# Second modulation in four strips, first transposes between columns, x1 as a product of its gate: one AdaLN block on eight cores

## The chip, the cores and the metric

The kernel runs on the 8 cores of one Trainium2 chip. Each core computes 128 of the 1024 rows of the output; all cores load all of x and all weights. The time is the device time of the slowest core in microseconds. Times in a row are counted from the first instruction of the profiled execution on core 0, its slowest core.

## The reference

One transformer block with adaptive layer norm and a mixture of experts, all float32:

```python
mod = (silu(c) @ wmod).reshape(1, 6, 1, -1)
sa, ca, ga, sb, cb, gb = (mod[:, i] for i in range(6))
ga, gb = sign(ga) * max(|ga|, 0.25), sign(gb) * max(|gb|, 0.25)
h = layernorm(x) * (1 + ca) + sa
x = x + ga * attention(h)       # 1024 rows, 16 heads of 16, 4 key/value groups
h = layernorm(x) * (1 + cb) + sb
x = x + gb * moe(h)             # 8 experts, top 2, 256 -> 2*256 -> 256
```

The width is 256. `sa, ca` are the first modulation, `sb, cb` the second, `ga, gb` the gates.

## The kernel before

Everything is written per engine, in an order fixed by hand; the engines meet by semaphores. A width of 256 is two chunks of 128 (`C` is 2), 1024 rows are eight tiles (`KT`). PSUM has eight banks, `ps[:, bank, :]`.

**Start.** TensorE makes the first modulation's four columns (`columns`, L824: weights of 128x128 against a vector, so that the result lies along partitions), transposes the normalised tiles (L858), and projects keys, values and queries (L868, L892). `keep_warm` (L830) multiplies a tile of ones into an unused bank. VectorE copies the columns out (L612, L613); ScalarE modulates chunk 0 (L416) and VectorE chunk 1 (L593), half of the rows (512) at a time.

**Attention.** There are four units `u`, one for each key/value group of four heads. For the softmax TensorE first makes scores of each head in two halves for the maximum only (`head_scores`, L925, into banks 0 to 2 in turn); VectorE reduces each half (L667) and splits the maximum of a unit into two parts (L699 to L704), TensorE transposes them into the queries ("shift", L944) and ScalarE copies them out (L464). Then come eight score steps of a unit (`unit_scores`, L957, banks 3 to 5; the exponential is ScalarE's L473), the weighting of the values (`values`, L973, 16 matmuls with 32 columns each, of which four lie side by side in four strips of partitions), the head rows ("norm", L981; VectorE divides by the sum, L676 and L678) and the transpose of two units' result ("attnT", L986). The steps "shift", "norm" and "attnT" all write bank 7. They share one counter: `MISC` lists them in the order of the program, and each waits until all before it in that list have been copied out (`misc_free_before`).

The table `BETWEEN` sets the order on TensorE: for each unit (and for unit 0 in two parts) eight tuples, one for each score step, of what is issued behind it. TensorE always issues the next score step first. ScalarE goes through the same table for its copies of "shift": each comes behind the exponential of its place. VectorE's order stands in its own code: it takes the maxima head by head, and normalises unit 0 behind both maxima of head 13 (L719).

The second modulation's four columns are made in the same way as the first's: two in front of the first maxima (L907), two in the first place of the table ("scale", L1001).

**Tail.** Behind the last values come the last head's rows, the output projection (L999), the residual in PSUM, the layer norm of x1 (L509, L734 to L738), its transposes (L1071), the second modulation (L515 and L741), the router (L1079), and the experts: gate and up in three products of rounded parts (L1094, L1095, L1099), the activation, its transpose (L1108) and the down product (L1117), which adds all experts in bank 0. At the end VectorE multiplies by the gate (L814) and adds x1 (L817), and SyncE stores. GpSimd makes the lower parts of the expert weights (L366) through most of the attention.

## Time and profile before

| | |
|---|---|
| runs | 92.61, 94.28, 92.58 us; median 92.61 |
| profiled execution | 92.59 us; span 90.8 on core 0, 89.9 to 90.8 on all |
| TensorE matmul, weight load | busy 93%, 78% of the span |
| VectorE, ScalarE, GpSimd | 67%, 52%, 47% |
| granted TensorE clock | 1.0 on core 0 |
| L830 (warm-up), L473 (exponentials), L667 (maxima) | 17.0, 18.6, 20.4 us busy |
| values blocks L973, score steps L957, score halves L925 | 8.4, 13.9, 11.5 us busy |

A busy share counts warm-up passes too, so TensorE's 93% is no measure of useful work; the chain of waits says what the end hung on, and the idle time in square brackets of a timeline row says whom an engine waited for. A float32 matmul is two records (two passes), one of rounded parts (fp32r) one.

### The profile page before, as it was taken

Reading aid. Unit: us, or ns where it says so; the run is one execution under the profiler, and the core shown is the slowest. Engines: PE = TensorE matmul, PEld = TensorE weight load, DVE = VectorE, ACT = ScalarE, POOL = GpSimd, SP = SyncE. Lnnn points to the kernel's source line nnn. Section 1 sums busy time; section 2 is a strip of 40 time slices with the busy share of each in tenths; the row PEclk is TensorE's granted clock in tenths of the full one; section 3 lists DMA queues with packets and bytes.
Section 4 is the critical chain, followed back from the end, with each engine's and each line's share of the span. In section 5 each row is a group of like instructions: output and inputs, shape, how many; then the busy total and the mean of one; then the engine's idle time right before and its main releaser. Section 6 shows DMA issues by size and latency. Waiting matters only on the chain.

```text
span 90.8 us, 1967 instructions; the slowest of 8 cores (89.9 to 90.8 us)
## 1 busy us (share of the span) xinstructions
PE 84.6 (93%) x701; PEld 70.6 (78%) x701; DVE 61.1 (67%) x167; ACT 46.9 (52%) x108; POOL 43.1 (47%) x46
## 2 busy tenths in 40 slices
PE   5999999999997999999999999999999999999960
PEld 5999999979985987677676658777988777788840
DVE  0560677596898899969978896774584994338030
ACT  5000223564686899988659988511315514446300
POOL 7940321300059988999999899897100000000000
PEclk9999999999999999999999999999999999999999
DMA  1589998998899700798000000000000000000001
GB/s 45 124 60 169 373 284 255 344 374 285 307 350 267 274 11 4 253 321 325 32 0 0 0 7 0 0 4 7 0 0 0 0 0 0 0 4 0 0 7 58
DMA packets 2650, 10.32 MB, mean 114 GB/s; under 512 B 440, under 2 KB 704, under 8 KB 1744
## 3 DMA queue, kind: packets, MB, share of 16 engines
q1 hardware_dynamic: 2640, 10.18, 37.2%
q8 instruction: 6, 0.10, 0.4%
q14 instruction: 4, 0.03, 0.1%
HBM read 10.05 MB, written 0.13 MB: 112 GB/s over the span
## 4 chain that ended last, share of the span: by engine, by line
PE 80%; ACT 8%; DVE 8%; issue 2%; DVEq 0%
PE ps L830 16%; PE ps L973 9%; PE ps L957 8%; PE ps L1117 8%; PE ps L925 5%; PE ps L868 5%; PE ps L1094 4%; PE ps L1095 4%; PE ps L1099 4%; DVE neg_half L667 4%; PE ps L824 3%; ACT probs L473 3%; PE ps L1063 2%; PE ps L1108 2%; PE ps L944 2%; ACT gu_high L487 2%
## 5 line engine op out<-in xcount | busy, mean ns | idle before, releaser
L667 DVE TENSOR_REDUCE neg_half<-ps 128x1 f32<-128x512 f32 x32 | 20.4, 685 | 2.5 <-PE ps L925 2.4
L473 ACT ACTIVATE probs<-ps 128x512 f32<-128x512 f32 (+1 forms) x40 | 18.6, 526 | 2.9 <-PE ps L957 2.5
L830 PE MATMUL ps<-warm 128*128 128x128 f32 x108 | 17.0, 317 | 1.0 <-DVE warm L597 1.0
L830 PEld LDWEIGHTS ps<-warm 128*128 128x128 f32 x108 | 15.9, 230 | 1.1 <-DVE warm L597 1.0
L957 PE MATMUL ps<-queries,keys 128*128 128x512 f32 (+1 forms) x40 | 13.9, 410 | 0.4 <-ACT probs L473 0.4
L925 PE MATMUL ps<-keys,queries 128*128 128x512 f32 x32 | 11.5, 423 | 0.0
L366 POOL TENSOR_TENSOR queries<-early,gu_high 128x512 fp32r<-128x512 f32 x8 | 11.1, 1409 | 0.7 <-DVE gu_high L689 0.7
L957 PEld LDWEIGHTS ps<-queries,keys 128*128 128x128 f32 x40 | 7.3, 190 | 3.7 <-ACT probs L473 1.9
L973 PE MATMUL ps<-probs,v_op 128*32 128x128 f32 x256 | 8.4, 275 | 0.0
L689 DVE CAST gu_high<-early 128x512 fp32r<-128x512 f32 x8 | 8.3, 1086 | 0.0
L324 POOL TENSOR_TENSOR rstd<-var_eps,minus_half 128x2 f32<-128x2 f32 (+1 forms) x5 | 3.7, 735 | 9.4 <-DVE var_eps L569 9.4
L973 PEld LDWEIGHTS ps<-probs,v_op 128*32 128x32 f32 x256 | 6.6, 110 | 1.6 <-issue 0.8
L409 ACT ACTIVATE early<-x_sb,minus_mean,rstd 128x256 f32<-128x256 f32 x4 | 2.4, 600 | 9.1 <-DVE minus_mean L586 9.1
L790 DVE SCALAR_TENSOR_TENSOR probs<-probs,ps 128x256 f32<-128x256 f32 x8 | 3.3, 418 | 5.4 <-ACT probs L530 5.4
L537 ACT COPY probs<-ps 128x256 f32<-128x256 f32 x8 | 3.0, 372 | 7.8 <-PE ps L1108 7.7
L925 PEld LDWEIGHTS ps<-keys,queries 128*128 128x128 f32 x32 | 5.8, 188 | 0.8 <-issue 0.2
L1094 PE MATMUL ps<-gu_high,keys 128*128 128x512 f32 x16 | 6.4, 400 | 0.0
L366 POOL TENSOR_TENSOR gu_low_own<-gu_first,gu_high 128x512 fp32r<-128x512 f32 x4 | 5.1, 1284 | 0.7 <-ACT gu_high L487 0.6
L562 DVE BATCH_NORM_STATS2 stats<-x_sb 128x6 f32<-128x256 f32 x8 | 3.0, 414 | 3.2 <-DMA x_sb<-in_x 3.2
L1099 PE MATMUL ps<-gu_high,keys 128*128 128x512 f32 x16 | 5.0, 394 | 0.0
L334 POOL TENSOR_SCALAR b_gu_raw<-b_gu_raw 40x256 f32<-40x256 f32 x1 | 0.9, 854 | 8.8 <-PE ps L925 8.8
L525 ACT ACTIVATE probs<-ps 128x256 f32<-128x256 f32 x8 | 3.1, 388 | 3.0 <-PE ps L1099 3.0
(141 smaller groups left out, 163.5 us busy)
## 6 DMA issues: line engine op xcount, KB each, us to landing
early<-in_wgu SPq DMA_DIRECT2D x3, 1024.0 KB, 7.1
x_sb<-in_x SPq DMA_DIRECT2D x4, 256.0 KB, 8.3
w_mod_b<-in_wmod_b SPq DMA_DIRECT2D x1, 1024.0 KB, 11.1
gu_first<-in_wgu SPq DMA_DIRECT2D x1, 1024.0 KB, 13.3
w_mod_b<-in_wdown SPq DMA_DIRECT2D x1, 1024.0 KB, 6.5
gu_first<-in_wdown SPq DMA_DIRECT2D x1, 1024.0 KB, 8.0
w_mod_a<-in_wmod_a SPq DMA_DIRECT2D x1, 512.0 KB, 8.7
w_qkv<-in_wqkv SPq DMA_DIRECT2D x1, 384.0 KB, 8.3
```

The lines of the kernel that those rows point to most:

```text
L366: nc.gpsimd.tensor_tensor(gu_low[e][:, c, :], w_gu[e // 2][:, e % 2, c, :], gu_high[:, e, c, :].bitcast(F32), ALU.subtract).then_inc(gu_lo, 1)
L473: nc.scalar.activation(probs[:, quad % PROB_BUFS, kt % 4, cols], ps[:, MAX_BANKS + n % SCORE_BANKS, cols], ACT.Exp, scale=1.0 / HD).then_i ...
L667: nc.vector.tensor_reduce(neg_half[:, n, half:half + 1], ps[:, at % MAX_BANKS, :], AXIS_X, ALU.max, negate=True).then_inc(max_done, 1)
L689: nc.vector.tensor_copy(gu_high[:, e, c, :], w_gu[e // 2][:, e % 2, c, :]).then_inc(gu_hi_dve, 1)
L830: nc.tensor.matmul(ps[:, bank, 0:P], warm[:, :], warm[:, :], start=True, stop=True)
L868: last = nc.tensor.matmul(ps[:, 4 + half, at:at + 2 * KV], hT[:, c, t * P:(t + 1) * P], w_qkv[:, c, D:QKV], start=(c == 0), stop=(c == C - 1))
L925: nc.tensor.matmul(ps[:, at % MAX_BANKS, :], q_max[:, g, i, :], k_op[:, g // 2, half * BLK:(half + 1) * BLK], start=True, stop=True).then_ ...
L957: nc.tensor.matmul(ps[:, MAX_BANKS + n % SCORE_BANKS, cols], k_op[:, u // 2, kt * P:(kt + 1) * P], q_exp[:, u, heads, :].rearrange("p i t ...
L973: last = nc.tensor.matmul(ps[i * VW:(i + 1) * VW, 6, 0:P], v_op[:, kt, u, :], probs[:, quad % PROB_BUFS, j, i * P:(i + 1) * P], start=(kt ...
L1094: nc.tensor.matmul(ps[:, bank, :], h2_high[:, c, :], gu_high[:, e, c, :], start=False, stop=False)
L1099: last = nc.tensor.matmul(ps[:, bank, :], h2_low[:, c, :], gu_high[:, e, c, :], start=False, stop=(c == C - 1))
L1117: last = nc.tensor.matmul(ps[:, 0, 0:D], actT[:, e % 2, c, :], w_down(e)[:, c, :], start=False, stop=(e == EXPERTS - 1 and c == IC - 1))
```

## The change

- The four columns of the second modulation are no longer made as columns. In the tail, in place of four warm-up matmuls, eight matmuls of 32 columns put them as rows into four strips of bank 2 (`modulation_strips`); ScalarE copies the bank, TensorE transposes it (`modulation_columns`), VectorE takes shift and scale out of it. "scale" leaves the table.
- w_mod_b is therefore read until then, and the transfer of `wdown` that takes its buffer comes behind the other one and behind the strips.
- Table: head 9 goes before shift 1; in unit 1 norm 0 goes before head 13, and shift 2 behind it, ahead of values 2; shift 3 goes behind values 3; norm 2 and the residual stand together.
- Start: each tile's two transposes follow one of the four columns, instead of a warm-up matmul. ScalarE takes the first columns out and modulates both chunks of the first half in four pieces of 256; the second half is in pieces of 256 too, chunk 1 on VectorE.
- x1 divided by the gate goes into bank 0 as the first product, so that the last multiplication by the gate gives the whole result. It takes a reciprocal and a product on VectorE; four of the warm-up matmuls ahead of the router and the last addition go. The sixth bias product of the experts moves behind the fifth expert.

The order on TensorE in unit 1 before, from the step behind head 12's scores (`waits` names the semaphores):

```order
L957 MATMUL ps<-queries,keys 128x512 [waits exp_done]
L944 MATMUL ps<-first_sb,qx 128x128 [waits shift_lo,shift_hi,misc_free]
L944 MATMUL ps<-first_sb,qx 128x128 x3
L925 MATMUL ps<-keys,queries 128x512 [waits q_ready,max_done,k_ready_act,k_ready_dve] x2
L981 MATMUL ps<-first_sb,attn_raw 128x128 [waits attn_evac,misc_free]
L957 MATMUL ps<-queries,keys 128x512 [waits exp_done] x2
L925 MATMUL ps<-keys,queries 128x512 [waits q_ready,max_done,k_ready_act,k_ready_dve] x2
L973 MATMUL ps<-probs,v_op 32x128 [waits attn_evac,exp_done]
```

and now (L963 is the score step, L987 norm, L931 the halves for the maxima, L950 shift, L979 values):

```order
L963 MATMUL ps<-queries,keys 128x512 [waits exp_done]
L987 MATMUL ps<-first_sb,attn_raw 128x128 [waits attn_evac,misc_free]
L931 MATMUL ps<-keys,queries 128x512 [waits q_ready,max_done,k_ready_act,k_ready_dve] x2
L963 MATMUL ps<-queries,keys 128x512 [waits exp_done] x2
L950 MATMUL ps<-first_sb,qx 128x128 [waits shift_lo,shift_hi,misc_free]
L950 MATMUL ps<-first_sb,qx 128x128 x3
L979 MATMUL ps<-probs,v_op 32x128 [waits attn_evac,exp_done]
L979 MATMUL ps<-probs,v_op 32x128 x15
L931 MATMUL ps<-keys,queries 128x512 [waits q_ready,max_done,k_ready_act,k_ready_dve] x2
```

Norm 0 now stands ahead of shift 2 in the counter's list, and head 14's scores (the last row) stand behind the values block.

The order on ScalarE now, from the last two exponentials of unit 1 to the fifth of unit 2 (L491 exponential, L482 copy of a shift, L499 copy of a unit's result):

```order
L491 ACTIVATE probs<-ps 128x512 [waits score_full]
L491 ACTIVATE probs<-ps 128x512 [waits pv_done,score_full]
L491 ACTIVATE probs<-ps 128x512 [waits score_full] x2
L482 CAST queries<-ps 128x512 [waits misc_full]
L491 ACTIVATE probs<-ps 128x512 [waits score_full]
L499 COPY attn_raw<-ps 128x128 [waits pv_done]
L491 ACTIVATE probs<-ps 128x512 [waits pv_done,score_full]
```

Before, the copy of shift 3 stood behind the fifth exponential of unit 2 and behind the copy of unit 1's result; it now stands behind the third.

The tail on TensorE now, from the output projection's first half to its second (L1005; L987 and L992 are the last head's rows, L1012 the strips, L1018 their transpose):

```order
L1005 MATMUL ps<-w_out,attnT 128x256 [waits misc_free,wout_gated,max_done]
L987 MATMUL ps<-first_sb,attn_raw 128x128 [waits attn_evac,misc_free]
L1012 MATMUL ps<-w_mod_b,silu_rep 32x128 [waits max_done]
L1012 MATMUL ps<-w_mod_b,silu_rep 32x128 x7
L992 MATMUL ps<-first_sb,attn 128x128 [waits misc_free]
L1018 MATMUL ps<-first_sb,mod_b_rows 128x128 [waits mod_b_copied]
L1005 MATMUL ps<-w_out,attnT 128x256 [waits misc_free]
```

Before, four warm-up matmuls stood in the place of the strips and one in the place of L1018.

The core of the diff:

```diff
@@ -45,13 +45,13 @@
 BETWEEN = {
-    (0, 0): ((("scale",),), (("head", 4),), (("gate", 0, 1),), (("head", 5),), (("shift", 0, 1), ("gate", 1, 0)), (),
+    (0, 0): ((), (("head", 4),), (("gate", 0, 1),), (("head", 5),), (("shift", 0, 1), ("gate", 1, 0)), (),
              (("head", 6),), (("gate", 1, 1),)),
-    (0, 1): ((("head", 7),), (), (), (("head", 8),), (), (("shift", 1, 1), ("head", 9)), (("values", 0),), (("head", 10),)),
-    (1, 1): ((), (), (("head", 11), ("values", 1)), (("head", 12),), (("shift", 2, 1), ("head", 13), ("norm", 0)), (),
-             (("head", 14), ("values", 2)), ()),
-    (2, 1): ((("head", 15),), (), (("values", 3),), (), (("shift", 3, 1),), (), (("norm", 1), ("values", 4)), ()),
-    (3, 1): ((), (), (("values", 5),), (("residual",),), (("norm", 2),), (), (("attnT", 0), ("values", 6)), ()),
+    (0, 1): ((("head", 7),), (), (), (("head", 8),), (("head", 9),), (), (("shift", 1, 1), ("values", 0),), (("head", 10),)),
+    (1, 1): ((), (), (("head", 11), ("values", 1)), (("head", 12),), (("norm", 0), ("head", 13)), (),
+             (("shift", 2, 1), ("values", 2), ("head", 14)), ()),
+    (2, 1): ((("head", 15),), (), (("values", 3), ("shift", 3, 1)), (), (), (), (("norm", 1), ("values", 4)), ()),
+    (3, 1): ((), (), (("values", 5),), (), (("residual",), ("norm", 2),), (), (("attnT", 0), ("values", 6)), ()),
 }
 LOW_ROW = 32
 GU_BANKS = (3, 4, 5, 6, 1, 2)
...
@@ -292,10 +297,11 @@
                     sp.wait_ge(kx_full, SLOTS * HALVES)
                 sp.dma_start(w_gu[i], wgu[:, 2 * i:2 * i + 2, :, :]).then_inc(gu_in[i], 16)
             n = EXPERTS // 2
-            for i in range(2):
+            for i in (1, 0):
                 if i == 0:
                     sp.wait_ge(gates_full, 2 * C)
+                    sp.wait_ge(mod_b_full, 1)
                 else:
                     sp.wait_ge(gu_lo, 2 * C)
...
@@ -410,11 +416,20 @@
                                      bias=minus_mean[:, t:t + 1]).then_inc(xn_act, 1)
-            def modulate(half):
+            def modulation_columns():
+                act.wait_ge(mod_a_full, 1)
+                act.wait_ge(warm_ready, 1)
+                nc.scalar.copy(shift_a[:, :], ps[:, 7, 0:C]).then_inc(mod_a_ready, 1)
+                nc.scalar.activation(scale_a[:, :], ps[:, 7, C:2 * C], ACT.Identity, bias=warm[:, 0:1]).then_inc(mod_a_ready, 1)
+
+            def modulate(tp, chunks):
+
                 act.wait_ge(mod_a_ready, 2)
-                act.wait_ge(xT_full, half + 1)
-                nc.scalar.activation(hT[:, 0, half * BLK:(half + 1) * BLK], ps[:, 2 * half, :], ACT.Identity,
-                                     scale=scale_a[:, 0:1], bias=shift_a[:, 0:1]).then_inc(hT_act, 1)
+                act.wait_ge(xT_full, tp // 2 + 1)
+                at = (tp % 2) * 2 * P
+                for c in chunks:
+                    nc.scalar.activation(hT[:, c, tp * 2 * P:(tp + 1) * 2 * P], ps[:, 2 * (tp // 2) + c, at:at + 2 * P],
+                                         ACT.Identity, scale=scale_a[:, c:c + 1], bias=shift_a[:, c:c + 1]).then_inc(hT_act, 1)
             def key_high(half):
...
@@ -441,11 +456,14 @@
             normalise(0)
             normalise(1)
-            modulate(0)
+            modulation_columns()
+            modulate(0, (0, 1))
+            modulate(1, (0, 1))
             normalise(2)
             normalise(3)
             key_high(0)
-            modulate(1)
+            modulate(2, (0,))
+            modulate(3, (0,))
             act.wait_ge(q_zero, 1)
             act.wait_ge(qf_ready, 1)
             for g in range(G):
...
@@ -713,13 +728,12 @@
                     split_shift(1, 0, 0)
                 if n % HPG == HPG - 1:
                     split_shift(n // HPG + 2, n // HPG, 1)
-                if n == HPG - 1:
-                    dve.wait_ge(misc_full, misc_count(("scale",)))
-                    nc.vector.tensor_scalar(scale_b[:, :], ps[:, 7, 0:C], 1.0, None, ALU.add).then_inc(misc_free, 1)
                 if n == 3 * HPG + 1:
                     normalise_heads(0)
             for i in HIGH_AT_DVE[0]:
                 gu_high_part(i)
+            dve.wait_ge(gates_ready, 1)
+            nc.vector.reciprocal(inverse_gate[:, :], gates[:, 1, :]).then_inc(inverse_ready, 1)
             for u in range(1, G - 1):
                 normalise_heads(u)
                 if u == G - 2:
...
@@ -728,6 +742,9 @@
                     gu_high_part(i)
             normalise_heads(3)
             attention_columns(1)
+            dve.wait_ge(mod_b_full, 2)
+            nc.vector.tensor_copy(shift_b[:, :], ps[:, 2, 0:2 * VW:VW]).then_inc(mod_b_ready, 1)
+            nc.vector.tensor_scalar(scale_b[:, :], ps[:, 2, 2 * VW:4 * VW:VW], 1.0, None, ALU.add).then_inc(mod_b_ready, 1)
             dve.wait_ge(proj_full, 1)
...
@@ -736,7 +753,9 @@
             dve.wait_ge(rstd_ready, PAIRS + 1)
             dve.wait_ge(x1_ready, 1)
             normalise(KT, x1[:, :], x1n[:, :])
-            dve.wait_ge(mod_b_ready, 1)
+            dve.wait_ge(inverse_ready, 1)
+            nc.vector.tensor_tensor(x1_by_gate[:, :], x1[:, :], inverse_gate[:, :], ALU.mult).then_inc(x1_by_ready, 1)
+            dve.wait_ge(mod_b_ready, 2)
             dve.wait_ge(xT_full, HALVES + 1)
             nc.vector.tensor_scalar(h2T[:, 1, :], ps[:, 2, 0:P], scale_b[:, 1:2], shift_b[:, 1:2], ALU.mult,
                                     ALU.add).then_inc(h2_dve, 1)
...
@@ -811,10 +830,7 @@
             dve.wait_ge(down_done, EXPERTS)
             dve.wait_ge(gates_ready, 1)
-            nc.vector.tensor_tensor(out_sb, ps[:, 0, 0:D], gates[:, 1, :], ALU.mult).then_inc(out_gated, 1)
-            dve.wait_ge(out_gated, 1)
-            dve.wait_ge(x1_ready, 1)
-            nc.vector.tensor_tensor(out_sb, out_sb, x1, ALU.add).then_inc(out_ready, 1)
+            nc.vector.tensor_tensor(out_sb, ps[:, 0, 0:D], gates[:, 1, :], ALU.mult).then_inc(out_ready, 1)
         @block.tensor
         def _(pe):
...
@@ -836,33 +862,19 @@
             pe.wait_ge(mod_a_in, 16)
             for i in range(2 * C):
                 last = columns(ps[:, 7, i:i + 1], w_mod_a, i * P)
-                if i < 2 * C - 1:
-                    keep_warm(5, 1)
-            last.then_inc(mod_a_full, 1)
-            keep_warm(5, 2)
-
-            def mod_b_column(bank, i):
-
-                pe.wait_ge(mod_b_in, 16)
-                return columns(ps[:, bank, i % C:i % C + 1], w_mod_b, D + i * P)
-
-            def transpose_half(half):
+                if i == 2 * C - 1:
+                    last.then_inc(mod_a_full, 1)
+                last = transpose_tile(i)
+            last.then_inc(xT_full, 1)
+
+            def project_half(half):
                 for t in range(half * HALF, (half + 1) * HALF):
-                    if t % 2 == 0:
-                        pe.wait_ge(xn_dve, t // 2 + 1)
+                    if half == 0:
+                        pe.wait_ge(hT_act, C * (t // 2 + 1))
                     else:
-                        pe.wait_ge(xn_act, t // 2 + 1)
-                    for c in range(C):
-                        at = (t % HALF) * P
-                        last = nc.tensor.transpose(ps[:, 2 * half + c, at:at + P], xn[:, t, c * P:(c + 1) * P], ident)
-                last.then_inc(xT_full, 1)
-
-            def project_half(half):
-
-                pe.wait_ge(hT_act, half + 1)
-                pe.wait_ge(hT_dve, half + 1)
-                for t in range(half * HALF, (half + 1) * HALF):
+                        pe.wait_ge(hT_act, C * (HALF // 2) + t // 2 - 1)
+                        pe.wait_ge(hT_dve, t // 2 - 1)
                     at = (t % HALF) * 2 * KV
                     for c in range(C):
                         last = nc.tensor.matmul(ps[:, 4 + half, at:at + 2 * KV], hT[:, c, t * P:(t + 1) * P],
...
@@ -998,14 +1004,22 @@
                 pe.wait_ge(misc_free, misc_count(("attnT", c)))
                 return nc.tensor.matmul(ps[:, 0, 0:D], attnT[:, c, :], w_out[:, c, :], start=False, stop=(c == C - 1))
-            def mod_b_scales():
-                misc_free_before(("scale",))
-                for c in range(C):
-                    last = mod_b_column(7, C + c)
-                last.then_inc(misc_full, 1)
+            def modulation_strips():
+
+                pe.wait_ge(max_done, HALVES * H)
+                for i in range(2 * C):
+                    for c in range(C):
+                        last = nc.tensor.matmul(ps[i * VW:(i + 1) * VW, 2, 0:P], silu_rep[:, c, 0:VW],
+                                                w_mod_b[:, c, D + i * P:D + (i + 1) * P], start=(c == 0), stop=(c == C - 1))
+                last.then_inc(mod_b_full, 1)
+
+            def modulation_columns():
+                pe.wait_ge(mod_b_copied, 1)
+                nc.tensor.transpose(ps[:, 2, 0:P], mod_b_rows[:, :], ident).then_inc(mod_b_full, 1)
             def gate_chunk(b, c):
+                pe.wait_ge(mod_b_in, 16)
                 pe.wait_ge(q_ready, G)
                 at = (0, 3 * D)[b]
                 nc.tensor.matmul(ps[:, 6, b * D:(b + 1) * D], silu_rep[:, c, :], w_mod_b[:, c, at:at + D],
...
@@ -1065,13 +1079,16 @@
             for e in range(GU_AHEAD - 1):
                 gate_up_bias(e)
-            keep_warm(2, 5)
+            pe.wait_ge(mod_b_ready, 2)
+            keep_warm(2, 4)
             pe.wait_ge(xn_dve, PAIRS + 1)
             for c in range(C):
                 last = nc.tensor.transpose(ps[:, (7, 2)[c], 0:P], x1n[:, c * P:(c + 1) * P], ident)
             last.then_inc(xT_full, 1)
             pe.wait_ge(x1_ready, 1)
-            keep_warm(0, 5)
+            keep_warm(0, 1)
+            pe.wait_ge(x1_by_ready, 1)
+            nc.tensor.matmul(ps[:, 0, 0:D], ident, x1_by_gate[:, :], start=True, stop=False)
             pe.wait_ge(h2_act, 1)
             pe.wait_ge(h2_dve, 1)
             pe.wait_ge(rwt_in, 16)
...
@@ -1079,11 +1096,10 @@
                 last = nc.tensor.matmul(ps[:, 7, 2 * P:2 * P + EXPERTS], h2T[:, c, :], rw_t[:, c, :], start=(c == 0),
                                         stop=(c == C - 1))
             last.then_inc(logit_full, 1)
-            gate_up_bias(GU_AHEAD - 1)
             def gate_up(e):
                 bank = GU_BANKS[e % len(GU_BANKS)]
-                if e >= GU_AHEAD:
+                if e >= GU_AHEAD - 1:
                     gate_up_bias(e)
                 pe.wait_ge(gu_lo, (e + 1) * C)
```

## Rows read from the trace of the kernel before

**Rows 1.** The page's chain of waits: share of the span by engine.
```profile
PE 80%; ACT 8%; DVE 8%; issue 2%; DVEq 0%
```
**Rows 2.** Pieces of the chain, core 0, start to 31 us: start, length, what.
```profile
13.54 0.55 PE ps L830 x4
14.09 0.89 PE ps L858 x8
...
16.04 2.04 PE ps L868 x16
...
20.01 2.05 PE ps L868 x16
...
23.37 0.79 PE ps L824 x8
24.16 0.35 PE ps L925
...
30.13 0.79 PE ps L824 x8
```
**Rows 3.** Timeline of ScalarE: start, length, instruction, [idle before].
```profile
23.08 0.58 ACT L436 CAST queries<-ps 128x512 fp32r<-128x512 f32 x1
...
69.68 0.83 ACT L530 ACTIVATE probs<-ps,half_score 128x256 f32<-128x256 f32 x2
```
**Rows 4.** Timeline of VectorE and ScalarE, 31 to 37 us.
```profile
31.41 5.10 DVE L667 TENSOR_REDUCE neg_half<-ps 128x1 f32<-128x512 f32 x8 [0.30 <-PE ps L925]
...
32.31 0.38 ACT L473 ACTIVATE probs<-ps 128x256 f32<-128x256 f32 x1 [0.16 <-PE ps L957]
```
**Rows 5.** Timeline of TensorE and VectorE in unit 1, 39 to 46 us.
```profile
39.34 0.50 PE L957 MATMUL ps<-queries,keys 128*128 128x512 f32 x1
...
44.75 0.33 PE L981 MATMUL ps<-first_sb,attn_raw 128*128 128x128 f32 x1 [0.20 <-ACT queries L464]
...
40.12 2.48 DVE L667 TENSOR_REDUCE neg_half<-ps 128x1 f32<-128x512 f32 x4 [0.74 <-PE ps L925]
...
43.22 2.48 DVE L667 TENSOR_REDUCE neg_half<-ps 128x1 f32<-128x512 f32 x4 [0.15 <-PE ps L925]
...
45.83 0.23 DVE L678 TENSOR_TENSOR attn<-ps,rden 128x64 f32<-128x64 f32 x1
```
**Rows 6.** Timeline in unit 2, 47 to 53 us, three engines.
```profile
47.97 1.29 DVE L667 TENSOR_REDUCE neg_half<-ps 128x1 f32<-128x512 f32 x2 [0.71 <-PE ps L925]
...
49.63 1.55 DVE L689 CAST gu_high<-early 128x512 fp32r<-128x512 f32 x1
...
50.16 0.60 PE L944 MATMUL ps<-first_sb,qx 128*128 128x128 f32 x4
...
51.44 0.33 PE L981 MATMUL ps<-first_sb,attn_raw 128*128 128x128 f32 x1 [0.16 <-ACT queries L464]
51.70 1.08 PE L973 MATMUL ps<-probs,v_op 128*32 128x128 f32 x32
...
50.80 0.59 ACT L464 CAST queries<-ps 128x512 fp32r<-128x512 f32 x1
```
**Rows 7.** The tail: pieces of the chain; the third row is a timeline's.
```profile
60.12 0.89 PE ps L830 x8
61.01 0.19 PE ps L986
...
64.88 0.46 ACT L515 ACTIVATE attn_raw<-ps,shift_b,scale_b 128x128 f32<-128x128 f32 x1 [1.68 <-PE ps L1071]
...
64.76 1.12 PE ps L830 x10
...
88.24 0.43 DVE attn_raw L817
```
**Rows 8.** Busy time by windows, L830 on TensorE at the start; last TensorE column: granted clock.
```profile
1.04:6.96 5.92, 5.92 (x27) 1.00 0.59 89
7.16:10.73 3.57, 3.57 (x34) 1.00 0.99 264
```
**Rows 9.** The page's DMA issues: KB each, us from issue to landing.
```profile
w_mod_b<-in_wdown SPq DMA_DIRECT2D x1, 1024.0 KB, 6.5
```

70 lines of the change are left out of this document (39 added, 31 removed).

## The prediction, written before the changed kernel ran

> **What bounds the kernel now.** I read the chain of waits first: TensorE has 80% of it, ScalarE and VectorE 8% each [rows 1]. So a microsecond taken out of TensorE's list counts, unless another engine is just behind. The pieces of that chain and the timeline then say who is just behind. At the start TensorE works through columns, warm-up passes and transposes before the first projection [rows 2]. From 31 to 37 us VectorE's maxima run without a gap and ScalarE is nearly full [rows 4]. In heads 10 to 15 VectorE needs 2.48 us for four maxima, so its place in the order matters there [rows 5]. From 64 us on TensorE is bound by its own list to the end [rows 7]. The profiled execution took 92.59 us with a span of 90.8; the median of the three runs is 92.61, so the sum is made against 92.59 and no correction is needed.
>
> **The start.** Behind the last column stand two warm-up matmuls (0.55) and eight transposes (0.89): the first projection begins at 16.04 [rows 2]. Now only the last tile's two transposes (0.22) stand behind the last column, which ends at about 13.54. ScalarE then makes two short copies (I take 0.45 for both) and from about 14.05 four pieces of 256 columns. Two scaled activations of that size took 0.83 together, so 0.36 apart [rows 3]; the first pair of tiles is ready at 14.9, the second at 15.6. The sixteen passes of the projection (2.04) start 1.1 us earlier. The second half gains as much: its transposes follow directly, its normalised tiles are ready by 16.6 because VectorE no longer modulates in between, and the split modulation removes the 0.2 us that the second projection waited at 20.01. I take **-1.2**; ends -0.6 (ScalarE, which now does all of the first modulation, is slower by one piece of 0.47 and its copies) and -1.3. Warm-up passes between columns go at no price: transposes of the same 0.11 us a pass take their place.
>
> **The eight column matmuls of the second modulation.** The first four (0.79 at 23.37) go, but the score that follows them at 24.16 also needs the query copy, which ScalarE ends at 23.66 [rows 2, 3]; with 0.06 for the hand-over it can begin at 23.72, where it began at 24.02 by the weight load: **-0.3** (ends 0 and -0.79). The other four (0.79 at 30.13) stand in front of the scores that ScalarE then waited for at 32.31; VectorE waited 0.30 for head 4's scores at 31.41 [rows 2, 4]. Without them ScalarE is 0.6 earlier, VectorE 0.4. TensorE cannot overtake VectorE here, since each score half waits for the maximum two before it: I take **-0.35** (0 to -0.79). Together the scores at 39.34 [rows 5] come 1.85 us earlier, at 37.5.
>
> **The new order of the steps.** All that write bank 7 go through one counter, in the order of the table. Before, the transposes of shift 2 came ahead of norm 0; now they come behind it, and so must wait until VectorE has normalised head group 0. VectorE's own list puts that behind all maxima of head 13. I follow it from the scores at 37.5: head 10's maximum starts at 38.3 (before 39.34 to 40.12, 0.78), four maxima 2.48, the split 0.47 (the 0.62 between 42.60 and 43.22 less the idle 0.15 shown there) to 41.3, four maxima from 41.4 to 43.9, reciprocal and product to 44.2 (before 43.22 to 46.06, with its last row) [rows 5]. TensorE has issued the last scores of its unit by 42.8 and stands for **1.5 us**. Then 0.44 for the four transposes (0.11 a pass), 1.1 for the values block with its entry, and only then head 14, which used to go ahead: its first maximum starts at 46.4 (before, it followed the product of 45.83 at once; 1.85 earlier that would be 44.2). Heads 14 and 15 are four maxima and a split, 2.95, to 49.35; before, the two of head 15 started at 47.97 and the shift's transposes stood at 50.16 [rows 5, 6]. They now start at 49.4. ScalarE's list now has the copy of shift 3 between the third and fourth exponential of unit 2, so it stands idle until 50.0; the fourth exponential ends at 51.1, the fifth at 52.0, each releases one of the last two score steps, and values 4 starts at about 52.6. Before it started at 51.70 [rows 6]. So here the kernel is 0.9 us behind where it was ahead by 1.85: the order costs **+2.75**. Two waits that it removes are inside that figure: TensorE's ahead of 44.75 and 51.44, behind a ScalarE copy [rows 5, 6]; the profile marks 0.20 and 0.16, and by the spacing of starts they come to about 0.4 each. Ends: +1.2, if only the first stand counts, and +3.2, if a pass or two more lies behind each of the waits. From values 4 to the projection the order is the same but for residual against one score step: 0.
>
> **The reciprocal of the gate** on VectorE stands behind its second weight cast. Its price for 256 elements lies between 0.23, the product of 64 elements [rows 5], and 1.55, a cast of 512 beside GpSimd [rows 6]; I take the nearer in size, about 0.4 to 1.5 according to GpSimd. The next step of VectorE, norm 1, comes only at 52.6, so at most 0.1 shows: 0. If norm 1 came as early as I count in the first rival, up to 1 us of VectorE's time would be late, though nobody waits for it before norm 2.
>
> **The strips.** Eight matmuls of 32 columns are sixteen passes. A values block has 32 passes in 1.08 us [rows 6], because its inner loop goes round the four strips; here each strip's four passes follow one another, and one strip's passes are 0.11 apart. Strips overlap only where one ends and the next begins: 4 x 0.33 plus the last pass, 1.4 us, and 0.2 to leave the narrow form, as behind each values block (from 0.54 for half of a values block to 16 x 0.11 = 1.8). They take the place of eight warm-up passes, 0.89, from whose end the chain goes on to the last head's transpose [rows 7]: **+0.75** (0 to +1.1). ScalarE's copy of the strips (0.3) and the transpose of it lie beside VectorE's copy of the attention columns: up to 0.1 more. The two short VectorE steps fit in the 0.8 us that it waits for the projection. The w_down transfer of 1 MB into the freed buffer now starts at about 62 instead of 34.8; landing took 6.5 us [rows 9], and its first reader comes at about 79, in the closing run of products: 0, and were that cover gone each us late would be a us of the end. SyncE's queue has the two transfers exchanged, so that the other one is not held up.
>
> The Trainium skill (TensorEngine Tiling (Array Packing), Key Properties) says that tiles work independently of each other and that a change of tiling mode drains the engine. The 0.2 us behind each values block agrees with the second; were the first true of strips issued one after the other, the strips would cost 0.54 and the time would come out at 92.6.
>
> **x1 over the gate.** Two warm-up passes and two passes of 256 columns replace ten warm-up passes (1.12) behind the transposed x1 [rows 7]. ScalarE's half of h2 was there at 65.34 (64.88 and 0.46), and by the chain the router's matmuls came behind the passes that run to 65.88 [rows 7]; I count 0.3 of that, as the pipeline overlaps: **-0.3** (0 to -0.5). One warm-up matmul less ahead of the transposes gives nothing: TensorE waits there for the normalised x1. The product on VectorE (0.43) fits in its wait for the transposes. The sixth bias matmul moves behind; where it stood it also cost a change of form: -0.1. The last addition, 0.43 [rows 7], is gone from the end: **-0.45**.
>
> **Sum:** -1.2 - 0.3 - 0.35 + 2.75 + 0.75 - 0.4 - 0.45 = +0.8, so 93.4 us.
>
> **Rivals.**
> First, *the stand does not arise*: VectorE reaches norm 0 before TensorE asks for shift 2, or ScalarE has the fourth exponential done. Against it: the counter's order and VectorE's list, both fixed. For it: my placing of VectorE rests on a chain of sums over 15 us. Then -1.85, the two removed waits -0.8 and the tail (0.75 - 0.4 - 0.45) -0.1 give 89.8, or 90.6 if those waits return elsewhere. Chance 0.17.
> Second, *only the first stand counts*: ScalarE's fourth exponential isn't held. Values 4 then starts near 51.1, the time is 91.9. Chance 0.13.
> Third, on the slower side, *the clock falls*: TensorE now stands 1.5 us in one piece, and again near 50. At the start its passes went 0.21 apart for 5.9 us (27 records) and 0.11 afterwards [rows 8], so it has a slower level of half the rate, and every us of TensorE work at that level costs one more. It decides from the point where the stand is long enough to lose the level; three us of work at it give 96.4. Against it: it stood for 0.4 us ahead of 44.75 and no spacing changed. Chance 0.05.
> The Trainium skill (TensorE: Matmul & The Clock Gate, Part 1) says that the clock's default is the lower level, 1.2 GHz against 2.4, and idle time brings it back; no row here shows it after the start.
> Forecast 0.60; the last 0.05 is a sum of small misses above 94.5.
>
> **Numbers.** Main case alone: 92.6 to 94.4, from the ends of the start, the order and the strips. The range reaches down over the second rival: 91.2 to 94.5. Faster by over 2% is below 90.8: 0.15, most of the first rival. Slower by over 2% is above 94.5: 0.10. Within: 0.75. Two per cent is about what measurements of this kernel can tell from no change.
>
> **What would show it.** First projection pass near 14.9; values 0 near 36.5; then TensorE idle for over 1 us ahead of shift 2's four transposes, released by VectorE's product; ScalarE idle for over 1 us ahead of shift 3's copy; values 4 near 52.6; sixteen strip passes over 1.3 to 1.5 us; one VectorE instruction between the last matmul and the store. If values 0 is not ahead by 1.5 us, the first terms are wrong; if the stand is under 0.5 us, the fourth is, and the kernel is faster.

## The result: one per cent slower, near the forecast by way of two errors that cancel

The changed kernel takes 93.42 us (median of 20 runs), the kernel before 92.72 (20 runs). In some executions of most kernels single cores ran at a mean granted clock of 0.96 to 0.98 and made the time longer, so the ratios here and below leave the lengthened executions out while the medians do not. The ratio is 1.0102, with a 95% interval of 1.0083 to 1.0121, so the change costs 0.8 to 1.1 us, about 0.94. The forecast was 93.4, of which +0.8 was the change.

Two quantities make up a time: the span of the slowest core, and what lies outside the spans. The slowest span went from 90.7 to 91.0 us (medians of the runs). The rest, time less longest span, went from 1.79 us (1.74 to 1.89 in 19 runs) to 2.43 (1.93 to 2.87 in 20). So 0.3 us came inside the spans and 0.64 outside, where the forecast had +0.8 and nothing.

The profiled run of the changed kernel took 93.68 us. Its rows, like those of every kernel below unless a core is named, are those of the slowest core, here core 6. The first lines of its page, and its list of queues, which answers to the page's chain and queues of before [rows 1]:

```profile
span 91.0 us, 1927 instructions; the slowest of 8 cores (89.7 to 91.0 us)
...
PE 81.4 (89%) x674; PEld 64.5 (71%) x674; DVE 58.0 (64%) x166; ACT 48.6 (53%) x115; POOL 42.8 (47%) x46
...
PEclk9999999999999999999999999999999999999999
...
q8 instruction: 5, 0.08, 0.3%
...
PE 64%; DVE 17%; DMA 8%; ACT 5%; issue 3%; SPq 0%
```

TensorE's share of the chain fell from 80% to 64%, VectorE's rose from 8% to 17%: the list of TensorE got shorter and now waits more for VectorE. The granted clock stayed at its higher level.

TensorE's timeline of the changed kernel, from the first projection to values 4 (start, duration, engine, line, operation, count, and in brackets the idle time ahead with what ended it):

```profile
14.87 2.02 PE L880 MATMUL ps<-w_qkv,early 128*128 128x128 f32 x16 [0.39 <-ACT early L431]
...
35.63 0.47 PE L931 MATMUL ps<-keys,queries 128*128 128x512 f32 x1 [0.32 <-DVE neg_half L682]
...
36.71 1.08 PE L979 MATMUL ps<-probs,v_op 128*32 128x128 f32 x32
...
44.48 0.66 PE L950 MATMUL ps<-first_sb,qx 128*128 128x128 f32 x4 [1.11 <-DVE attn L693]
...
52.71 1.08 PE L979 MATMUL ps<-probs,v_op 128*32 128x128 f32 x32
```

The projection starts at 14.87, where 14.9 was foretold, and values 0 at 36.71, where 36.5 was. Then comes the stand of TensorE ahead of shift 2's transposes, ended by VectorE's product of norm 0. The last row is values 4. Before, shift 2 came first and norm 0's transpose behind it, at 44.75 with 0.20 of idle time [rows 5]. VectorE and ScalarE in the same stretch:

```profile
43.99 0.17 DVE L691 RECIPROCAL rden<-ps 128x4 f32<-128x4 f32 x1
44.20 0.22 DVE L693 TENSOR_TENSOR attn<-ps,rden 128x64 f32<-128x64 f32 x1
46.62 2.48 DVE L682 TENSOR_REDUCE neg_half<-ps 128x1 f32<-128x512 f32 x4 [2.20 <-PE ps L931]
50.14 1.75 DVE L736 RECIPROCAL inverse_gate<-gates 128x256 f32<-128x256 f32 x1
52.82 0.18 DVE L691 RECIPROCAL rden<-ps 128x4 f32<-128x4 f32 x1 [0.93 <-PE ps L987]
50.38 0.59 ACT L482 CAST queries<-ps 128x512 fp32r<-128x512 f32 x1 [1.58 <-PE ps L950]
```

This is a ring of three waits. TensorE stands until VectorE has divided head group 0. VectorE then stands 2.20 us until TensorE has brought head 14, which the stand delayed. ScalarE stands 1.58 us at the copy of shift 3, which needs head 15's maxima. The tail of the changed kernel:

```profile
61.07 0.66 PE L1012 MATMUL ps<-w_mod_b,silu_rep 128*32 128x128 f32 x16
61.74 0.14 PEld L992 LDWEIGHTS ps<-first_sb,attn 128*128 128x128 f32 x1 [0.27 <-DVE attn L693]
61.84 0.27 ACT L525 COPY mod_b_rows<-ps 128x128 f32<-128x128 f32 x1 [1.14 <-PE ps L1012]
88.43 0.42 DVE L833 TENSOR_TENSOR attn_raw<-ps,gates 128x256 f32<-128x256 f32 x1 [3.57 <-PE ps L1135]
```

The sixteen strip passes took 0.66 us, half of what was foretold, and TensorE then waited 0.27 for VectorE all the same. One VectorE instruction stands between the last matmul and the store.

To compare kernels stretch by stretch I use all eight cores, since the cores' first projections start up to 0.9 us apart (15.18 to 16.04 in the kernel before). Each number is the median over the eight cores of the start of the passage (us from that core's first instruction), read from one profiled execution each. The row of the second out projection is its last pass, the end is the last instruction:

```
                      before  changed  old_order  order_alone  strips_alone  x1gate_alone
first projection       15.36    14.48    14.35      15.57        15.70         16.59
values 0               37.69    36.26    35.72      38.32        37.26         38.89
values 4               51.05    52.25    49.07      54.30        50.62         52.23
out projection, 1st    58.62    59.83    56.66      61.89        58.20         59.81
out projection, 2nd    61.22    62.31    59.40      64.44        60.78         62.57
router                 65.05    65.78    62.87      68.26        64.61         66.08
gate and up, first     65.73    66.23    63.33      68.94        65.29         66.54
last matmul            86.70    87.53    84.60      89.92        86.26         87.84
end                    90.10    90.46    87.53      93.31        89.65         90.78
```

Differences between neighbouring rows, changed less before, are: -0.88 to the first projection, -0.55 to values 0, +2.63 to values 4, 0.01 to the out projection, -0.12 to its second half, -0.36 to the router, -0.23 to the first product, +0.33 to the last matmul, -0.47 to the end. They add to +0.36. Of x1gate_alone and strips_alone only differences behind the first projection are used, as that projection starts up to 4.6 and 3.1 us apart on their eight cores. From there on the cores of a kernel agree: to values 0 it is 21.49 to 21.58 in strips_alone, 22.27 to 22.35 in the kernel before.

A second measure that I quote below is the *typical span*: the median of all spans, in all runs of a kernel, of cores whose mean granted clock was 0.995 or more. It is 90.3 us for the kernel before (146 cores; 90.3 to 90.45 on the chips of the later groups) and 90.5 for the changed one (156).

### The profile page after: what moved, and what is told of

It is laid out like the page before. It is cut to its first block, busy times and chain, and to the rows that moved or that the text cites. A ratio compares the mean times of both kernels' runs of the same rounds, so it can differ in the third digit from the quotient of the medians.

```text
span 91.0 us, 1927 instructions; the slowest of 8 cores (89.7 to 91.0 us)
## 1 busy us (share of the span) xinstructions
PE 81.4 (89%) x674; PEld 64.5 (71%) x674; DVE 58.0 (64%) x166; ACT 48.6 (53%) x115; POOL 42.8 (47%) x46
## 4 chain that ended last, share of the span: by engine, by line
PE 64%; DVE 17%; DMA 8%; ACT 5%; issue 3%; SPq 0%
DVE neg_half L682 11%; DMA x_sb<-in_x 8%; PE ps L979 8%; PE ps L1135 8%; PE ps L963 6%; PE ps L931 5%; PE ps L880 4%; PE ps L1110 4%; PE ps L1115 4%; PE ps L1111 4%; PE ps L950 3%; PE ps L1126 2%; PE ps L855 2%; PE ps L1077 2%; ACT probs L491 2%
## 5 line engine op out<-in xcount | busy, mean ns | idle before, releaser
L491 ACT ACTIVATE probs<-ps 128x512 f32<-128x512 f32 (+1 forms) x40 | 18.6, 526 | 3.2 <-PE ps L963 2.8
L963 PE MATMUL ps<-queries,keys 128*128 128x512 f32 (+1 forms) x40 | 13.2, 395 | 1.3 <-ACT probs L491 1.3
L931 PE MATMUL ps<-keys,queries 128*128 128x512 f32 x32 | 12.3, 435 | 0.8 <-ACT queries L451 0.4
L846 PE MATMUL ps<-warm 128*128 128x128 f32 x78 | 10.9, 303 | 1.0 <-DVE warm L617 1.0
L846 PEld LDWEIGHTS ps<-warm 128*128 128x128 f32 x78 | 10.6, 218 | 1.1 <-DVE warm L617 1.0
L963 PEld LDWEIGHTS ps<-queries,keys 128*128 128x128 f32 x40 | 7.2, 188 | 5.2 <-ACT probs L491 3.7
L979 PE MATMUL ps<-probs,v_op 128*32 128x128 f32 x256 | 8.4, 275 | 0.0
L931 PEld LDWEIGHTS ps<-keys,queries 128*128 128x128 f32 x32 | 5.8, 187 | 2.9 <-issue 1.7
L979 PEld LDWEIGHTS ps<-probs,v_op 128*32 128x32 f32 x256 | 6.6, 109 | 1.6 <-ACT probs L491 1.0
L704 DVE CAST gu_high<-early 128x512 fp32r<-128x512 f32 x8 | 5.2, 696 | 0.0
```

Source lines behind the costliest of these rows:

```text
L491: nc.scalar.activation(probs[:, quad % PROB_BUFS, kt % 4, cols], ps[:, MAX_BANKS + n % SCORE_BANKS, cols], ACT.Exp, scale=1.0 / HD).then_i ...
L704: nc.vector.tensor_copy(gu_high[:, e, c, :], w_gu[e // 2][:, e % 2, c, :]).then_inc(gu_hi_dve, 1)
L846: nc.tensor.matmul(ps[:, bank, 0:P], warm[:, :], warm[:, :], start=True, stop=True)
L931: nc.tensor.matmul(ps[:, at % MAX_BANKS, :], q_max[:, g, i, :], k_op[:, g // 2, half * BLK:(half + 1) * BLK], start=True, stop=True).then_ ...
L963: nc.tensor.matmul(ps[:, MAX_BANKS + n % SCORE_BANKS, cols], k_op[:, u // 2, kt * P:(kt + 1) * P], q_exp[:, u, heads, :].rearrange("p i t ...
L979: last = nc.tensor.matmul(ps[i * VW:(i + 1) * VW, 6, 0:P], v_op[:, kt, u, :], probs[:, quad % PROB_BUFS, j, i * P:(i + 1) * P], start=(kt ...
```

## The experiments

### The order of the steps

**old_order** puts the table back, except that "scale" stays out (rows of unit 1 and 2 shown):

```diff
-    (1, 1): ((), (), (("head", 11), ("values", 1)), (("head", 12),), (("norm", 0), ("head", 13)), (),
-             (("shift", 2, 1), ("values", 2), ("head", 14)), ()),
-    (2, 1): ((("head", 15),), (), (("values", 3), ("shift", 3, 1)), (), (), (), (("norm", 1), ("values", 4)), ()),
+    (1, 1): ((), (), (("head", 11), ("values", 1)), (("head", 12),), (("shift", 2, 1), ("head", 13), ("norm", 0)), (),
+             (("head", 14), ("values", 2)), ()),
+    (2, 1): ((("head", 15),), (), (("values", 3),), (), (("shift", 3, 1),), (), (("norm", 1), ("values", 4)), ()),
```

Expected:

> The changed kernel with the table of steps as it was before, except that the step of the scale columns stays out. My theory: the new order costs 2.6 us (the trace of the changed kernel has values 0 at 36.71, 1.62 ahead of the kernel before, and values 4 at 52.71, 1.01 behind it), so this runs at 93.4 - 2.6 = 90.8 us, 0.98 of the kernel before; values 4 near 50.1. Rival: VectorE's maxima bound this stretch anyway, and the time comes back as waits on them: 92 to 92.7 us. Second rival: the cost of the change is in its tail, and this stays at 93.2 or above.

Measured: 90.8 us, ratio 0.9806 (0.9739 to 0.9873), typical span 87.6. All other parts of the change, kept, make the kernel about 1.8 us faster than before; the order alone had turned that into a loss. In its timelines both stands are gone:

```profile
41.27 0.60 PE L950 MATMUL ps<-first_sb,qx 128*128 128x128 f32 x4
43.76 1.28 DVE L682 TENSOR_REDUCE neg_half<-ps 128x1 f32<-128x512 f32 x2
45.76 1.29 DVE L682 TENSOR_REDUCE neg_half<-ps 128x1 f32<-128x512 f32 x2 [0.72 <-PE ps L931]
48.60 0.59 ACT L482 CAST queries<-ps 128x512 fp32r<-128x512 f32 x1
```

Shift 2's transposes start without a wait, VectorE goes from the product of norm 0 to head 14 at once, and ScalarE's copy of shift 3 has no idle time ahead of it.

**norm0_back** takes back only the row of unit 1, **shift3_back** only the row of unit 2. Expected:

> The changed kernel with one row of the table as before: in unit 1 shift 2 comes ahead of norm 0 again, head 14 ahead of values 2. Shift 3 keeps its new place. My theory: VectorE's idle 2.20 us ahead of head 14's maxima comes from the first stand alone, and the late shift 3 follows from it, so most of the 2.6 us comes back: 91.1 us (90.8 to 91.6). Rival, as my prediction had it: each of the two moves has a cost of its own, the first about 1.5 and the second about 1.2 us: 91.9 to 92.2 us.

> The changed kernel with another row of the table as before: shift 3 two score steps later, behind the fourth exponential of unit 2. Shift 2 stays behind norm 0. My theory: ScalarE no longer stands for 1.58 us ahead of shift 3's copy, but it then has to wait for the copy later, since VectorE's head 15 is what is late: 0.4 to 0.8 us come back, 92.6 to 93.0. Rival, the two costs are apart: 1.2 us come back, 92.2. Second rival: nothing comes back, 93.4, as the whole delay is VectorE's.

Measured: norm0_back 92.12 us, ratio 0.9971 (0.9937 to 1.0006), typical span 89.1. shift3_back 92.24 us, ratio 0.9981 (0.9957 to 1.0005), typical span 89.3. From the changed kernel's 90.5 these are 1.4 and 1.2 us. The row of unit 1 holds two moves, shift 2 behind norm 0 and head 14 behind values 2; no run has one without the other, so the 1.4 us are the price of both. My theory for the first, that nearly all would come back, fell; its rival, which was the prediction's own account, held. The one place can be read off ScalarE's timeline of norm0_back, the other off TensorE's of shift3_back:

```profile
49.82 0.59 ACT L482 CAST queries<-ps 128x512 fp32r<-128x512 f32 x1 [1.45 <-PE ps L950]
```

```profile
44.59 0.66 PE L950 MATMUL ps<-first_sb,qx 128*128 128x128 f32 x4 [1.11 <-DVE attn L693]
```

With the first stand gone, ScalarE still waits 1.45 us for shift 3: its place alone, ahead of the fourth exponential, is too early, since head 15's maxima end only at 48.6 there and their split at 49.0. With shift 3 back, the first stand is as long as before. From values 0 to values 4 (medians over the cores as above) it is 15.99 us in the changed kernel, 14.53 without the first, 14.72 without the second, 13.35 without both: 1.46 and 1.27, and 2.64 together. They hardly overlap.

**order_alone** is the kernel before with the new table (its "scale" kept). Expected:

> The kernel before with the new table of steps alone (its scale columns kept). My theory: the order costs the same 2.6 us here, 95.3 us, 1.028 of the kernel before, with TensorE standing for about 1.1 us ahead of shift 2's transposes. Rival: it costs more in the changed kernel, because there the start and the removed columns brought TensorE ahead of VectorE; without them 1.0 to 1.8 us, 93.7 to 94.5.

Measured: 95.44 us, ratio 1.0314 (1.0263 to 1.0365), +2.9 us. The stand is the same there, to the hundredth:

```profile
46.31 0.66 PE L944 MATMUL ps<-first_sb,qx 128*128 128x128 f32 x4 [1.11 <-DVE attn L678]
```

So the order costs 2.9 us with the other parts (typical span 87.6 to 90.5) and 3.1 without (90.3 to 93.4), and does not depend on TensorE's being early. Of the 2.9, 2.64 lie between values 0 and 4. Another 0.41 lie between the first projection and values 0 (21.37 to 21.78; 0.42 in order_alone): the new table issues head 9 ahead of shift 1, and TensorE then stands for VectorE's maxima at 35.63 (0.32, above), a wait that old_order's timeline does not have. A part is given back: 2.74 us from the first to the second out projection in old_order, 2.48 in the changed kernel. The reason stands at x1gate_alone, below.

### The other three parts, each alone on the kernel before

**start_alone**: the first transposes between the columns and ScalarE's modulation in four pieces.

```diff
-                if i < 2 * C - 1:
-                    keep_warm(5, 1)
-            last.then_inc(mod_a_full, 1)
-            keep_warm(5, 2)
+                if i == 2 * C - 1:
+                    last.then_inc(mod_a_full, 1)
+                last = transpose_tile(i)
+            last.then_inc(xT_full, 1)
```

> The kernel before with the new start alone: transposes between the columns, the first modulation in four pieces on ScalarE. My theory: the start brings the first projection pass from 16.04 to 14.9 and the second from 20.01 to 18.6, and nearly all of it reaches the end: -1.1 us, 91.6 (ratio 0.988). Rival: the wait comes back on VectorE's maxima, which run without a gap from 31 to 37 us and set that stretch: -0.5 us or less, 92.2 or above.

Measured: 92.6 us, ratio 0.9844 (0.9804 to 0.9884), typical span 89.4, so -0.9. The ratio says -1.4, but rests on three runs of the kernel before, of which two were at 93.5 and 93.9; I go by the span. The rival, that VectorE's maxima take it back, falls.

**strips_alone**: the eight column matmuls out, the strips and their transpose in.

```diff
+            def modulation_strips():
+
+                pe.wait_ge(max_done, HALVES * H)
+                for i in range(2 * C):
+                    for c in range(C):
+                        last = nc.tensor.matmul(ps[i * VW:(i + 1) * VW, 2, 0:P], silu_rep[:, c, 0:VW],
...
-            keep_warm(2, 4)
+            modulation_strips()
```

> The kernel before with the strips alone: eight column matmuls gone from the early part, sixteen strip passes in the tail in place of warm-up passes. My theory after the trace: the columns give 0.3 and 0.35 and the strips, 0.66 us long, cost nothing: -0.6 us, 92.1 (ratio 0.9935). Rival, as my prediction had it, strips at +0.75: +0.1 us, 92.8. Second rival: of the scale columns nothing comes back, since VectorE sets that stretch: -0.3.

Measured: 94.6 us beside 94.43 for the kernel before on that chip, medians of all runs; the ratio of 0.9857 (0.9739 to 0.9974) rests on two runs against three. The typical span is 89.5, so -0.8. From the first projection to values 0 it takes 21.56 us instead of 22.33: the columns gave 0.77, against 0.65 foretold. From the first to the second out projection it takes 2.58 instead of 2.60: the strips cost nothing.

**x1gate_alone**: the product in place of warm-up passes, the reciprocal, the moved sixth bias product, no last addition.

```diff
-            keep_warm(0, 5)
+            keep_warm(0, 1)
+            pe.wait_ge(x1_by_ready, 1)
+            nc.tensor.matmul(ps[:, 0, 0:D], ident, x1_by_gate[:, :], start=True, stop=False)
...
-            gate_up_bias(GU_AHEAD - 1)
```

> The kernel before with x1 over gate alone: the reciprocal behind VectorE's second weight cast, two passes in place of ten warm-up passes, the sixth bias product moved, no last addition. Prediction's terms: -0.3 - 0.1 - 0.45 = -0.85, 91.9 (ratio 0.991). Rival, by the trace of the changed kernel: the router is 0.34 earlier but the last matmul is not, as 0.35 us come back between the first products and the end (0.23 of it the bias product): -0.45, 92.3 (0.995). Second rival: the reciprocal of 1.75 us delays norm 1 here, and the gain is gone.

Measured: 95.08 us (91.86 to 96.44) beside 94.43, and no ratio. The typical span is 89.8, so -0.5, near the rival's figure. By the table: router 0.32 earlier, the first product another 0.22, the last matmul 0.33 later, the end 0.46 earlier; and the second out projection 0.16 later. That last figure is a price of the reciprocal, as nothing else of this part stands ahead of that place. VectorE before, and in x1gate_alone on core 2:

```profile
57.71 2.69 DVE L689 CAST gu_high<-early 128x512 fp32r<-128x512 f32 x3
60.31 0.17 DVE L676 RECIPROCAL rden<-ps 128x4 f32<-128x4 f32 x1
```

```profile
57.22 2.84 DVE L692 CAST gu_high<-early 128x512 fp32r<-128x512 f32 x3
59.98 0.17 DVE L679 RECIPROCAL rden<-ps 128x4 f32<-128x4 f32 x1
```

In both the division of the last heads (the second row) stands right behind weight casts, with no idle time on any of the eight cores, so in this stretch VectorE is the one that is waited for. The division starts 1.02 us behind the first out projection before, 1.18 in x1gate_alone and 1.14 in old_order (medians). In the changed kernel, where values 4 come late, the casts are done in time; VectorE waits there for TensorE, and the division starts at 0.89:

```profile
61.18 0.18 DVE L691 RECIPROCAL rden<-ps 128x4 f32<-128x4 f32 x1 [0.26 <-PE ps L987]
```

The three add to -2.2 us of span, and old_order, which has them all, has -2.7; 0.5 us more than the sum. From the first projection to the end (medians over the cores) they do add: -0.18, -0.79 and -0.55 alone, -1.56 in old_order. So the rest lies ahead of the first projection, which starts at 14.85 in start_alone's profiled execution and at 14.35 in old_order's. In the other kernels with the same start it lies between 14.43 and 14.95, so one execution each does not show whether the three help each other there.

### The strips

**strips_one** puts all sixteen passes into the first strip, on four column ranges of the bank; the second modulation's columns are then not those of the reference.

```diff
-                        last = nc.tensor.matmul(ps[i * VW:(i + 1) * VW, 2, 0:P], silu_rep[:, c, 0:VW],
+                        last = nc.tensor.matmul(ps[0:VW, 2, i * P:(i + 1) * P], silu_rep[:, c, 0:VW],
```

> The changed kernel with its sixteen strip passes all in the first strip of 32 columns of TensorE, on four column ranges of the bank, so that no two can lie beside each other; the second modulation's columns are then wrong. My theory: they overlapped across the strips although each strip's passes are issued one behind the other, so here they take 1.5 to 1.8 us (0.11 a pass) where they took 0.66. Rival: passes of 32 columns are short in themselves, 0.04 each, wherever they lie: 0.66 again.

```profile
62.93 1.93 PE L1012 MATMUL ps<-w_mod_b,silu_rep 128*32 128x128 f32 x16
```

1.93 us for the same sixteen passes, one every 0.109 us. So the 0.66 us come from strips side by side. The second out projection then comes 3.68 us behind the first, where it was 2.48 in the changed kernel: of the 1.27 us that the strips got longer, 1.20 reach it. In the records of the changed kernel four passes start within 0.04 us, and each next four 0.11 to 0.13 us after the four ahead. Passes of one strip start 0.109 us apart, so such four must be of different strips, although each strip's four passes were issued in a row.

**strips_round** exchanges the loops, so that the issue goes round the strips.

```diff
-                for i in range(2 * C):
-                    for c in range(C):
+                for c in range(C):
+                    for i in range(2 * C):
```

> The changed kernel with the two loops of the strips exchanged, so that the matmuls go round the four strips as those of the values do, where they went strip by strip. Theory 1: TensorE takes passes ahead of their turn where their strip is free, and the order of issue makes no difference: 0.66 us for the sixteen again. Theory 2: the four passes of one float32 matmul are what lies side by side in the changed kernel, or neighbouring strips only; then the round order differs, by 0.2 us or more either way. The time stays within 0.3 us of the changed kernel's in both.

```profile
61.21 0.65 PE L1012 MATMUL ps<-w_mod_b,silu_rep 128*32 128x128 f32 x16
```

0.65 us, and 93.72 us in all (one run). The order of issue makes no difference for a run of sixteen passes: the first theory holds.

### The 0.64 us outside the spans

The three parts alone have 1.84 to 1.88 us outside the span (medians), order_alone 1.79. Only kernels that have all parts have more: the changed one 2.43, old_order 2.60, norm0_back 2.51, shift3_back 2.48. The page of queues shows one difference: the queue of the program's own code has 6 packets of 16 KB in the kernel before, 5 in the changed one.

```profile
q8 instruction: 6, 0.10, 0.4%
```

That is the line of the kernel before. TensorE's list is 27 matmul passes shorter, 674 for 701. **after_pad** lengthens it at the end, with waits that are long fulfilled:

```diff
             down(EXPERTS - 1)
+            for _ in range(50):
+                pe.wait_ge(warm_ready, 1)
```

> The changed kernel with 50 waits on a semaphore that has long been raised, behind TensorE's last matmul. What stands open: the time of a run less its longest span is 1.79 us in the kernel before and 2.43 us (median) in the changed one, so 0.64 of its 0.9 us lie outside the spans. My theory: TensorE's program is shorter now (674 matmuls, 701 before), and its last piece of program is fetched only behind the end: the profile of the kernel before counts 6 packets in the queue q8 instruction, the changed one 5. With the waits the fetch comes ahead of the end again: 6 packets, 1.8 us outside the span, 92.8 us, ratio 1.003. Rival: the time outside comes from the two more semaphores or the larger buffers, and stays at 2.4: 93.4, 1.010. Second rival: the waits themselves last longer than the store and cost time.

Measured: 1.82 us outside the span (1.78 to 1.92), and 6 packets. But 93.5 us, ratio 1.0109 (1.0052 to 1.0166): no faster than the changed kernel. The first half of the theory holds, the gain does not come. The store's issue in after_pad and in the changed kernel, each with its span:

```profile
span 91.3 us, 1953 instructions; the slowest of 8 cores (91.0 to 91.3 us)
q8 instruction: 6, 0.10, 0.4%
88.67 0.35 SPq L311 DMA_DIRECT2D out<-attn_raw  x1
```

```profile
88.88 0.35 SPq L311 DMA_DIRECT2D out<-attn_raw  x1
```

From the store's issue to the end are 2.63 us here (2.36 to 2.76 on the eight cores), and 2.12 in the changed kernel (2.11 to 2.13). In the records of the queue the sixth packet starts 1.6 to 2.0 us ahead of the end of the output's last packet in after_pad, on every core, and takes 0.9 to 1.3 us: it falls into the output's transfer. TensorE's waits themselves, the second rival, do not set the end: on core 1 the last one ended at 89.84, and SyncE went on from the output's landing at 90.97. In the kernel before the packet starts 2.6 to 6.8 us ahead. In the changed kernel five cores have it 1.9 to 2.6 us *behind* the output's last packet, and three show none, presumably since their record ends before it.

**old_order_pad** is the same on old_order:

> The changed kernel with the order of steps as it was before, and the same 50 waits at the end of TensorE's list. It is meant to be the fastest: by the theory 90.8 - 0.65 = 90.1 us, ratio 0.973. By the rival (two more semaphores) 90.8, 0.981.

Measured: 90.82 us, ratio 0.979 (0.9744 to 0.9836); 1.84 outside, typical span 88.1 instead of 87.6. Again what goes outside comes back inside. The cores of these two padded kernels show how. The output's first packet starts some 0.8 us behind the store's issue. On two cores the code packet had ended 0.55 and 0.59 us behind the issue, and from issue to end it took 2.14 and 2.16. On the thirteen cores where it ended 0.78 to 1.21 us behind the issue it took 2.36 to 2.76, each time 1.5 to 1.6 us more than the packet's end. So the output waits for a code packet that is still under way when its own packets are due.

**old_order_early_pad** moves the waits to the start:

```diff
-            pe.wait_ge(warm_ready, 1)
+            for _ in range(5):
+                pe.wait_ge(warm_ready, 1)
             keep_warm(5, WARM_UP)
+            for _ in range(25):
+                pe.wait_ge(warm_ready, 1)
```

> The changed kernel with the order of steps as before and 30 waits on a semaphore long raised, 5 ahead of TensorE's warm-up passes and 25 behind them, where it waits for w_mod_a anyway (0.9 us idle in the changed kernel). The 50 waits at the end brought the time outside the span from 2.43 to 1.82 us, but the fetched piece then fell together with the output's transfer, and from the store's issue to the end of the span there were 2.62 us where there had been 2.1. My theory: with the waits at the start the fetch comes ahead of the store; 1.8 us outside the span, 2.1 behind the store's issue, 6 packets in q8 instruction, 90.1 us, ratio 0.973. Rival: what counts is not when the fetch comes, and the 2.6 us or the 2.4 us remain: 90.7 or more, 0.980. Second rival: the waits delay the first columns and cost what they bring.

Measured: 91.21 us, ratio 0.976 (0.9594 to 0.9926), which decides nothing. Two waits became one instruction, so there were only some 15 more. The sixth packet came behind the output on five cores (by 1.6 to 2.5 us) and ahead of it on three; the time outside was 1.88 to 2.73. From the store's issue to the end it was 2.10 to 2.20: on the three cores the packet ended 0.25 to 0.67 us behind the issue, in time for the output. So the collision went, but on five cores the packet still came late, presumably since the list was still a few instructions short. The cores of all profiled executions fit that: with 1478 entries in TensorE's trace the packet comes behind the output or not at all in the record (on all cores but one, in strips_round), with 1493 on five of eight, with 1504 (both padded kernels) on none, with 1510 and 1511 (start_alone and strips_alone) on one of eight each, with 1515 (x1gate_alone) and 1527 on none. Whether 0.6 us are to be had stays open.

## Why the prediction came out right, and where it did not

**The start, -1.2: too much.** It was read on core 0, the profile's slowest, which began its first projection at 16.04 [rows 2] where the median core began at 15.36. By medians the first projection came 0.88 earlier (slowest core against slowest 1.17), another 0.17 came behind it, up to values 0, in start_alone, whose typical span fell by 0.9. The mechanism is as foretold: ScalarE's pieces release the projection (0.39 of idle time at 14.87).

**The columns, -0.3 and -0.35: right.** 0.77 in strips_alone. With the old order, start and columns bring values 0 forward by 1.97 (37.69 to 35.72), where 1.85 was foretold.

**The order, +2.75: right in mechanism and place, near in size.** 2.63 from values 0 to 4, in two stands of 1.46 and 1.27, each with its own cause as described; "only the first stand counts", the second rival, is excluded by norm0_back and shift3_back, "the stand does not arise" by the trace. Ahead of shift 2 it measured 1.11 where I had 1.5, and values 4 came at 52.71, where 52.6 was foretold. Not foretold was the row of unit 0's second half: I took it at nothing, and it costs 0.41 ahead of values 0. And 0.26 of the order's price come back in the tail, where VectorE's casts are then done in time.

**The reciprocal, 0: near, wrong in its price.** Between 0.4 and 1.5 us were assumed; it takes 1.75. In the changed kernel VectorE is idle for 0.93 behind it. In old_order norm 1's division starts right behind it, yet from values 4 to the out projection it takes 7.59 us, as before (7.57). Behind that, nobody was to wait for it, and TensorE did: 0.16 up to the second out projection in x1gate_alone. In the changed kernel the late order hides this.

**The strips, +0.75: the step that failed.** I laid each strip's passes behind one another and got 1.4 us; they take 0.66, less than the eight warm-up passes (0.89) whose place they take, and behind them TensorE still waits for VectorE's division (0.27 in the changed kernel). The second out projection came 0.12 earlier than before, not 0.75 later. The lower bound of that term, 0, was the value. The Trainium skill (TensorEngine Tiling (Array Packing), Key Properties) says that tiles work independently of each other. The prediction weighed this rule, worked out 0.54 us for the strips by it, and set it aside; by it the sum would have been 92.6, as it wrote, or 92.5 by its own terms (0.54 + 0.2 - 0.89 in place of +0.75). The trace agrees with the rule: 0.66, with four strips at once, and strips_one, where all passes go to one tile, at 1.93.

**x1 over the gate, -0.3 and -0.1: -0.26.** The router came 0.36 earlier and the first product 0.23 more, but 0.33 were given back up to the last matmul. Of that 0.23 are the sixth bias product, which stands now in the run of products: it was moved, not hidden, as TensorE has no idle time on either side. I had counted its old place and not its new one. Nor did the change of form go: the first product is now the first pass of rounded parts behind the router, and its next pass starts 0.32 us later instead of 0.23, which is the rest of the 0.33.

**The last addition, -0.45: right,** 0.47.

**Outside the spans, not in the sum: +0.64.** The sum was made against the profiled execution's own time with all that lies around its span taken as fixed. It was not.

**The clock, third rival: excluded,** since the granted clock stayed at the higher level through a stand of 1.11 us.

So the parts inside the spans came to +0.36 instead of +0.8, the strips being the larger part of the difference, and 0.64 that no step had made up for it. The value of 93.4 owes its closeness to that; the sign, and the stand that causes it, do not.

## What to carry to other kernels

When a step is moved in a list with a counter that all writers of one buffer share, look up what is now ahead of it in that counter and when the other engine gets there: the moves in one row cost 1.4 us, those in another 1.2, and the new order as a whole, 2.9, cost more than the rest of the change had won, 2.7. Read offsets on all cores, as the slowest core's early part may be late for reasons of its own. And a change that shortens an engine's list can change the time outside the span; compare time less span before you look for a cause inside.
